# A cross network on one core: other engines for the second layer's sum, and its diagonal product in 64-row halves

**Trace summary.** The page is one execution under the profiler, slowest core; times in us unless marked ns, Lnnn a source line. Parts: engine busy times, 40 slices in busy tenths (PEclk is TensorE's granted clock), DMA queues, the critical chain, the costliest instruction groups (busy, mean ns, idle before and its releaser), DMA issues.

```text
span 1346.8 us, 21658 instructions
## 1 busy us (share of the span) xinstructions
PE 1247.0 (93%) x5752; PEld 985.7 (73%) x5752; DVE 1180.9 (88%) x3489; ACT 862.3 (64%) x2765; POOL 1059.0 (79%) x958
## 2 busy tenths in 40 slices
PE   0079999999999999999999999999999999999997
PEld 0057777787778877787777877788777877788776
DVE  1269999988999899988999889998999889998981
ACT  1137776657766687657676577666876577665772
POOL 7758878888888878888888888888788887655562
PEclk9989999999999999999999999999999999999998
DMA  7752422213222242212422232222422132211000
GB/s 219 171 116 69 91 78 63 72 56 76 58 65 69 62 94 70 68 42 56 95 72 64 57 76 73 52 67 62 99 69 64 47 62 82 72 60 60 7 1 1
DMA packets 146064, 95.54 MB, mean 71 GB/s; under 512 B 110720, under 2 KB 119478, under 8 KB 145510
## 3 DMA queue, kind: packets, MB, share of 16 engines
q1 hardware_dynamic: 134788, 89.01, 23.8%
q0 software_dynamic: 9984, 2.58, 2.8%
q10 hardware_dynamic: 1168, 2.56, 0.5%
HBM read 86.43 MB, written 10.79 MB: 72 GB/s over the span
## 4 chain that ended last, share of the span: by engine, by line
DVE 36%; PE 33%; issue 13%; POOL 11%; ACT 3%; SPq 2%; DMA 1%; DVEq 0%; POOLq 0%; ACTq 0%
DVE scaled_y L625 27%; PE p_y L927 7%; PE p_y L928 7%; PE p_y L929 7%; POOL emb L466 6%; PE p_top L839 5%; DVE prod L570 4%; DVE prod_low L582 4%; ACT scaled_y L699 2%; PE p_cross L828 1%; POOL scaled_y L484 1%; POOL scaled_y L480 1%; ACT x_diag L708 1%; POOL scaled_y L476 1%; PE p_x L908 1%
## 5 line engine op out<-in xcount | busy, mean ns | idle before, releaser
L625 DVE SCALAR_TENSOR_TENSOR scaled_y<-p_y,x0R,scaled_y 128x128 f32<-128x128 f32 x2944 | 803.1, 339 | 72.1 <-PE p_y L929 55.1
L699 ACT ACTIVATE scaled_y<-p_y,x0R 128x128 f32<-128x128 f32 x2048 | 582.6, 377 | 172.2 <-PE p_y L929 163.1
L927 PE MATMUL p_y<-w_high,x_high 128*128 128x512 f32 (+1 forms) x1280 | 551.8, 431 | 21.4 <-DVE scaled_y L625 16.0
L929 PE MATMUL p_y<-w_high,x_low 128*128 128x512 f32 (+1 forms) x1280 | 499.6, 390 | 0.0
L928 PE MATMUL p_y<-w_low,x_high 128*128 128x512 f32 (+1 forms) x1280 | 499.3, 390 | 0.0
L466 POOL DMA_INDIRECT emb<-in_tbl,ids_sb x273 | 287.3, 1052 | 78.2 <-issue 67.9
L927 PEld LDWEIGHTS p_y<-w_high,x_high 128*128 128x128 f32 x1280 | 241.6, 189 | 131.1 <-DVE scaled_y L625 72.5
L677 ACT ACTIVATE prod_high<-prod 128x512 fp32r<-128x512 f32 (+2 forms) x224 | 143.2, 639 | 238.7 <-DVE prod L570 233.1
L929 PEld LDWEIGHTS p_y<-w_high,x_low 128*128 128x128 f32 x1280 | 241.1, 188 | 51.8
L928 PEld LDWEIGHTS p_y<-w_low,x_high 128*128 128x128 f32 x1280 | 243.0, 190 | 44.8
L484 POOL TENSOR_TENSOR scaled_y<-scaled_y 128x512 f32<-128x512 f32 x128 | 192.8, 1506 | 40.7 <-DVE scaled_y L625 27.4
(11 more groups left out here) (58 smaller groups left out, 770.6 us busy)
## 6 DMA issues: line engine op xcount, KB each, us to landing
pair_b<-x_twice SPq DMA_DIRECT2D x32, 702.0 KB
pair_b<-x_twice SPq DMA_DIRECT2D x32, 468.0 KB
pair_a<-x_twice SPq DMA_DIRECT2D x32, 234.0 KB
pair_b<-x_twice SPq DMA_DIRECT2D x32, 234.0 KB
x_twice<-emb SPq DMA_DIRECT2D x64, 78.0 KB, 3.8
emb<-in_tbl,ids_sb POOLq DMA_INDIRECT x273
pair_b<-x_twice SPq DMA_DIRECT2D x32, 88.0 KB
x_rows<-emb_df ACTq DMA_DIRECT2D x8, 312.0 KB, 3.8
```

Of the source, the lines that this page charges most:

```text
L625: dve.scalar_tensor_tensor(total, p_y[k % YBANKS][:, i * P:(i + 1) * P], x0R[:, UG * g + u, f:f + 1], total, ALU.mult, ALU.add).then_inc(s ...
L699: last = act.activation(scaled_y[:, n % RING, a, i, :], p_y[k % YBANKS][:, i * P:(i + 1) * P], ACT.Copy, scale=x0R[:, UG * g + u, BF * b + ...
L927: pe.matmul(bank, x1_high[:, g % 2, columns], high, start=True, stop=False)
L929: pe.matmul(bank, x1_low[:, g % 2, columns], high, start=False, stop=True).then_inc(y_ready, 1)
```

**Timings so far.**

- time, median of 3 runs: 1345.07 us (1343.46 to 1350.25)
- the profiled execution: 1348.6 us, its span 1346.8 us
- TensorE (PE) busy: 1247.0 us, 93% of the span
- VectorE (DVE) busy: 1180.9 us, 88%
- GpSimd (POOL) busy: 1059.0 us, 79%
- ScalarE (ACT) busy: 862.3 us, 64%
- chain that ended last, by engine: DVE 36%, PE 33%, issue 13%, POOL 11%, ACT 3%
- its largest line: DVE scaled_y L625, 27%
- granted TensorE clock over the span: 0.995 of full speed

**Computes.**

```python
for W in (f0, f1, f2):                                  # x0 = xk = e at first
    z = jnp.einsum('bfd,bgd->bfgd', x0, xk).reshape(b, f * g, d)
    cur = jnp.einsum('bpd,pm->bmd', z, W)               # 128 outputs m
    outs.append(cur); xk = cur
z = jnp.sum(jnp.concatenate(outs, axis=1), axis=-1)
h = jnp.concatenate([z, dense_ctx], axis=1)
h = jnp.maximum(h @ W_top1 + b_top1, 0.0)
h = jnp.maximum(h @ W_top2 + b_top2, 0.0)
y = h @ W_top3
```

**Modification.** ScalarE scales 5 of the 10 blocks into five strips instead of 4 (k of even number), and VectorE accumulates the other 5 into the first strip block. GpSimd joins blocks 1 to 4 by 3 additions of 512 columns, and VectorE then sums the 8 strips that are left (blocks 0 and 1) by one reduce (`fold`) into `x2T`; the last unit of all has no join, and one reduce over 20 strips (`fold_last`). The diagonal is held in 4 columns of samples instead of 8: its upper 64 rows carry the first four samples of a unit, its lower 64 rows the last four. Each unit's product becomes two of 64 rows and 160 columns, into different banks, and the four units of a group are multiplied in one go at k = 38 of the next group. Their results lie in the banks `p_cross`, `p_x1` and `p_top`, and ScalarE takes them out by four copies. Layer 3 is multiplied in ten consecutive slots (t = 42 to 51) instead of every second one from 26, and the tower's slots move by a few. `h1`, `h2` and `r3` share their memory with `emb_1`.

```diff
@@ -66,12 +66,13 @@
     BF = 4
     BLOCKS = -(-F // BF)
-    BY_ACT = (0, 3, 5, 7)
+    BY_ACT = (0, 2, 4, 6, 8)
     BY_DVE = tuple(b for b in range(BLOCKS) if b not in BY_ACT)
...
@@ -81,7 +82,8 @@
     GB = UG * BLOCKS
     ACTS = len(BY_ACT)
     SUMS = F - BF * ACTS
-    JOINS = 5
+    JOINS = 3
+    FOLD_AT = 8
     RING = 3
...
@@ -94,14 +96,15 @@
     LAG, COPY_LAG = 1, 1
-    CONTRACT_AT = ((2, 8, 14, 20), (56, 62, 68, 74), (82, 88, 94, 100), (122, 128, 134, 140))
+    CONTRACT_AT = 38
     X0R_COPY_AT = 84
     HALVES = 2
+    CROSS_OUTS = 4
     L3_FIELDS = 4
-    L3_AT = tuple(26 + 2 * i for i in range(-(-F // L3_FIELDS)))
-    TOP1_AT, TOP2_AT, TOP3_AT = (50, 51, 53, 54), (61, 63), 70
-
-    DIAG_AT = ((22, 25, 28, 31), (75, 76, 77, 79), (101, 102, 104, 105), (142, 144, 147, 149))
+    L3_AT = tuple(42 + i for i in range(-(-F // L3_FIELDS)))
+    TOP1_AT, TOP2_AT, TOP3_AT = (56, 57, 59, 60), (65, 67), 72
+
+    DIAG_AT = (6, 12, 18, 24)
     GATHERS_FROM = 10
     PER_UNIT = 3
...
@@ -474,24 +479,13 @@
                 pool.wait_ge(scaled, ACTS * n + 3)
                 pool.tensor_tensor(blocks[:, 1], blocks[:, 1], blocks[:, 2], ALU.add).then_inc(joined, 1)
-
-                pool.wait_ge(scaled, ACTS * n + 4)
-                pool.wait_ge(joined, JOINS * n + 1)
+                pool.wait_ge(scaled, ACTS * n + 5)
+                pool.tensor_tensor(blocks[:, 3], blocks[:, 3], blocks[:, 4], ALU.add).then_inc(joined, 1)
+                if UG * g + u == GATHERS_FROM and has_second_next(c):
+
+                    gather_waits(c + 2)
+                pool.wait_ge(joined, JOINS * n + 2)
                 pool.tensor_tensor(blocks[:, 1], blocks[:, 1], blocks[:, 3], ALU.add).then_inc(joined, 1)
-
-                pool.wait_ge(summed, SUMS * (n + 1))
-                pool.wait_ge(joined, JOINS * n + 2)
-                pool.tensor_tensor(blocks[:, 1], blocks[:, 1], blocks[:, 0], ALU.add).then_inc(joined, 1)
-                pool.wait_ge(joined, JOINS * n + 3)
-                pool.tensor_tensor(blocks[:, 1, 0:2], blocks[:, 1, 0:2], blocks[:, 1, 2:4], ALU.add).then_inc(joined, 1)
-                if UG * g + u == GATHERS_FROM and has_second_next(c):
-
-                    gather_waits(c + 2)
-                pool.wait_ge(joined, JOINS * n + 4)
-
-                wait(pool, cross_summed, UG * (group(c, g) - 1))
-                pool.tensor_tensor(x2T[:, g % 2, u, :], blocks[:, 1, 0, :], blocks[:, 1, 1, :],
-                                   ALU.add).then_inc(joined, 1)
             gather_waits(0)
             gather(0, range(F))
...
@@ -594,6 +589,22 @@
                 dve.reduce_sum(r1_part[:, UG * g:UG * (g + 1), :],
                                p_x1[:].rearrange("p (u j d) -> p u j d", d=D, j=J), AX.X).then_inc(parts_ready, 1)
+            def fold(n):
+
+                g, u = n // UG, n % UG
+                dve.wait_ge(joined, JOINS * (n + 1))
+                wait(dve, cross_summed, g - 1)
+                dve.reduce_sum(x2T[:, g % 2, u, :], scaled_y[:, n % RING, 0:2].rearrange("p a b n -> p n (a b)"),
+                               AX.X).then_inc(folded, 1)
+
+            def fold_last():
+
+                n = U * CHUNKS - 1
+                dve.wait_ge(scaled, ACTS * (n + 1))
+                dve.wait_ge(summed, SUMS * (n + 1))
+                dve.reduce_sum(x2T[:, (GRP - 1) % 2, UG - 1, :], scaled_y[:, n % RING].rearrange("p a b n -> p n (a b)"),
+                               AX.X).then_inc(folded, 1)
+
             def r1_out(c):
...
@@ -638,6 +649,8 @@
                     for k in range(GB):
                         if k % BLOCKS in BY_DVE:
                             sum_block(c, g, k // BLOCKS, k % BLOCKS)
+                        if k % BLOCKS == FOLD_AT and (c or g or k >= BLOCKS):
+                            fold(unit(c, g, k // BLOCKS) - 1)
                         if g == GRP - 1 and k == X1_LOW - 1:
                             r1_out(c)
                         if not is_last(c, g):
...
@@ -649,6 +662,7 @@
                                 x1_in(*after(c, g))
             chunks(dve, body, None)
+            fold_last()
         @block.scalar
         def _(act):
...
@@ -691,7 +705,7 @@
                 act.wait_ge(y_ready, GB * group(c, g) + k + 1)
                 if a == 0:
-                    wait(act, joined, JOINS * (n - RING + 1))
+                    wait(act, folded, n - RING + 1)
                     if g % 2 == 0 and u == 0:
                         act.wait_ge(x0R_in[g // 2], 16 * (c + 1))
@@ -700,27 +714,25 @@
                                           scale=x0R[:, UG * g + u, BF * b + i:BF * b + i + 1])
                 last.then_inc(scaled, 1)
-            def diag(c, g, part):
-                if g % 2 == 0 and part == 0:
-
-                    act.wait_ge(x0R_in[g // 2], 16 * (c + 1))
-                for j in range(J // 4 * part, J // 4 * (part + 1)):
-                    act.activation(x0_diag[:, :, j, :], x0R[:, UG * g:UG * (g + 1), :], ACT.Copy,
-                                   scale=own_sample[:, j:j + 1]).then_inc(diag_ready, 1)
-
-            def cross_out(c, g, units):
-
-                for u in units:
-
-                    act.wait_ge(cross_summed, UG * group(c, g) + u + 1)
-                    at = J * (UG * g + u)
-                    act.activation(cross[:, :, at:at + J],
-                                   p_cross[:, 0:J * FB].rearrange("p (j f) -> p f j", f=FB),
-                                   ACT.Copy).then_inc(cross_ready, 1)
+            def diag(c, g, j):
+                act.activation(x0_diag[:, :, j, :], x0R[:, UG * g:UG * (g + 1), :], ACT.Copy,
+                               scale=own_sample[:, j:j + 1]).then_inc(diag_ready, 1)
+
+            def cross_out(c, g):
+
+                act.wait_ge(cross_summed, group(c, g) + 1)
+                at = J * UG * g
+                to = cross[:, :, at:at + J * UG].rearrange("p f (u h j) -> p h f u j", h=2, j=JH)
+                from_cross, from_x1, from_top = (bank[:, 0:n * JH * FB].rearrange("p (u j f) -> p f u j", u=n, f=FB)
+                                                 for bank, n in ((p_cross, 3), (p_x1, 3), (p_top, 2)))
+                act.activation(to[:, 0, :, 0:3], from_cross, ACT.Copy).then_inc(cross_ready, 1)
+                act.activation(to[:, 1, :, 1:4], from_x1, ACT.Copy).then_inc(cross_ready, 1)
+                act.activation(to[:, 1, :, 0:1], from_top[:, :, 0:1], ACT.Copy).then_inc(cross_ready, 1)
+                act.activation(to[:, 0, :, 3:4], from_top[:, :, 1:2], ACT.Copy).then_inc(cross_ready, 1)
             def r3_out(c):
                 act.wait_ge(top_summed, top_use(c, 0) + 1)
-                act.activation(r3[:], p_top[:, 0:P], ACT.Copy).then_inc(top_evac, 1)
+                act.activation(r3, p_top[:, 0:P], ACT.Copy).then_inc(top_evac, 1)
             def h1_out(c):
                 act.wait_ge(top_summed, top_use(c, 1) + 1)
...
@@ -798,14 +810,16 @@
                                 x1_out(*after(c, g))
                         evacuate(c, t - LAG)
                         rows_out(c, t - COPY_LAG)
-                        if t in DIAG_AT[g]:
-                            diag(c, g, DIAG_AT[g].index(t))
+                        if k in DIAG_AT and (c or g):
+                            diag(*before(c, g), DIAG_AT.index(k))
                 if not (c == 0):
                     act.wait_ge(out_stored, 16 * c)
             def end():
-                cross_out(LASTC, GRP - 1, range(UG))
+                for j in range(JH):
+                    diag(LASTC, GRP - 1, j)
+                cross_out(LASTC, GRP - 1)
                 r3_out(LASTC)
                 h1_out(LASTC)
                 h2_out(LASTC)
...
@@ -815,25 +829,32 @@
         @block.tensor
         def _(pe):
-            def contract(c, g, units):
-
-                for u in units:
-                    n = unit(c, g, u)
-                    if u == 0:
-
-                        pe.wait_ge(diag_ready, J * (group(c, g) + 1))
-
-                    pe.wait_ge(joined, JOINS * (n + 1))
-                    wait(pe, cross_ready, n)
-                    pe.matmul(p_cross[:, 0:J * FB], x2T[:, g % 2, u, :],
-                              x0_diag[:, u, :, :].rearrange("p j f -> p (j f)"),
-                              start=True, stop=True).then_inc(cross_summed, 1)
+            def contract(c, g, l1_of):
+
+                pe.wait_ge(diag_ready, JH * (group(c, g) + 1))
+                pe.wait_ge(folded, unit(c, g, UG - 1) + 1)
+                pe.wait_ge(top_evac, top_use(c, 0))
+                pe.wait_ge(parts_ready, l1_of)
+                wait(pe, cross_ready, CROSS_OUTS * group(c, g))
+                for u, halves in enumerate((((p_cross, 0), (p_top, 0)), ((p_cross, 1), (p_x1, 0)),
+                                            ((p_cross, 2), (p_x1, 1)), ((p_top, 1), (p_x1, 2)))):
+                    for half, (bank, at) in enumerate(halves):
+                        if bank is p_top and half == 0:
+
```

(64 more changed lines are left out.)

**Forecast.** TensorE was taken to bound the groups with layer 3 and the tower, VectorE the others. 1345 - 9 + 4 + 2 = 1342, a little more gain for even ScalarE/VectorE alternation, so 1338 us, range 1314 to 1364.

**After the run.** Change in run time: +8.5%.

The changed kernel takes 1461.01 us (median of 4 runs, 1459.15 to 1464.03) against 1347.2 us of the kernel before in the same comparison (1343.46 to 1350.25). The ratio is 1.0848, 95% interval 1.081 to 1.0886: slower by 114 us. 1338 us was forecast.

A forecast was written before the change was run, and what follows sets the result against it.

The forecast's parts named there:

- The price of the fold: VectorE's fold of 1,024 elements: about 1.13 us against 1.09 us for four scaled sums, +0.04 us a unit, 5 us over 128.
- The reading that VectorE paces the groups without the tower and TensorE the tower's group: Steady state: TensorE sets the pace where layer 3 and the tower share it, VectorE with products and sums in other groups.
- TensorE's gain: Diagonal products cost 69 us in all; overlapping half-rows save up to 34 us, of which some 9 us at best pass on.
- the prediction's two bounds: Half-row diagonal products on TensorE: if the parts overlap, half of 0.54 us a unit goes; if not, nothing.
- 9 us off in the groups that TensorE sets: Only the groups set by TensorE, about a quarter, pass the diagonal's saving on: some 9 us at best.
- The stall that the prediction feared: Contraction in one go waits for VectorE's last reduce; VectorE and ScalarE run dry 0.6 us a group, more in layer 3: 1365 us.
- GpSimd's part: GpSimd, busy 131.94 us of a 154 us chunk, gets lighter and releases nothing that waits; no time was counted.
- ScalarE had the room: ScalarE takes four more scalings, 1.14 us a unit, 18 us a chunk, less the halved diagonal, and has room for them.
- The end: At the kernel's end the four units contract and leave PSUM together: about +2 us.

**Why the prediction was wrong.**

**The main cause.** The time rose by 114 us, from 1347 to 1461. The larger part comes from VectorE's fold, a reduce that steps 512 bytes from element to element and takes 1.98 us a unit in place of four scaled sums of 0.273 us each. With nothing changed but the order in which the fold takes its elements, neighbours in place of steps of 512 bytes, the kernel took 1409 us, 52 less. The new way of summing, put alone into the kernel before, took 1403 us (+56); the old way, put back into the changed kernel, brought it from 1461 to 1382 (-79). The smaller part comes from contracting (multiplying with the diagonal) four units in one go, which drives layer 3 and the tower into a single group: the kernel with the one go, its half-row products and its new slots, but the old sum, is that one of 1382 us (+35). No run parts these three from each other.

**The price of the fold was the step that failed.** The prediction put 1,024 elements at 1.13 us, from a reduce of 512 elements at 0.680 us and an operation of 128 at 0.339 us, and called it a wash against 1.09 us (+0.04 us a unit, 5 us in the working and 4 in its sum). Both of those run over neighbouring elements. With the fold over neighbouring elements it took 1.207 us, so the price per element was nearly right for that case; the step of 512 bytes adds 0.78 us. The Trainium skill, "SBUF — State Buffer", in the section "Door 1: The DMA port swizzle", says that memory has lines of 16 bytes and that an access that crosses to a new line pays. The runs agree with it in direction, 1.98 against 1.21 us; that section gives no size for VectorE, the runs do. The fold was 1.92 to 2.03 us in every instance, and over neighbouring elements 1.20 to 1.22 us. Of the 127 in each kernel 126 and 119 lay beside an addition of GpSimd, and the others took as long, so it is not GpSimd that holds the fold up. The excess is (1.98 - 1.09) x 4 = 3.6 us a group; the groups without the tower grew by 75.9 / 24 = 3.2 us on average.

**Where VectorE sets the time, its excess passes on.** The reading that VectorE paces the groups without the tower and TensorE the tower's group was right for the changed kernel: VectorE is busy 40.23 of 40.88 us in the one and TensorE 48.66 of 48.66 us in the other. For the kernel before it was right for the tower's group alone; in the others TensorE was busy as long as VectorE (36.4 and 36.0 of 37.3 us on average). From 1.98 us to 1.21 us to a copy of 0.42 us the fold shrinks by 99 and then 100 us over 127 units, and the time by 52 and 45 us, about half. Some 22 us of each step fall into the tower's seven groups, which stayed at 48.6 to 48.8 us on average. In the other 24 the fold took 3.1 us a group less each time, VectorE was busy only 2.2 and 2.5 us less, and the groups became 2.0 us shorter. Part of the gap is that VectorE's products and low parts became longer, from 12.3 to 12.8 and 13.2 us a group over the whole trace; the rest stays open.

**TensorE's gain is there and goes nowhere.** The half-row products overlap: four units take 1.29 us in place of 2.16, near the better of the prediction's two bounds, half of it. The Trainium skill, "TensorE: Matmul & The Clock Gate", "Part 3: Packing small matmuls — row/col tiling", says that small products in distinct row groups run concurrently; the trace agrees, with starts 0.01 to 0.04 us apart. But the prediction counted 9 us off in the groups that TensorE sets, and those grew. The products into the tower's bank lay in two groups before, 40 instructions and 90, since layer 3 began in the group ahead, and lie almost all in one after, 4 and 134. Before, part of layer 3 ran in a group that was not set by it: with the one go and the old sum that group lost these products and still took 38.6 us, against 38.4 before (at a granted clock of 0.96 in place of 1.00). Now it can start only after the one go at k = 38, and must be over before the next go, since the go writes into the same bank. So the group went from 44.5 us to between 48.2 and 49.4 us, with the fold at 1.98, 1.21, 1.06 or 0.42 us and with no fold at all: some 4 us in each of 7 groups, 30.0 us in the changed kernel. The products into the tower's bank account for that: 6.2 us more in the group, less the 0.97 us of the go's own that are among them and the 0.87 us that the overlap saves, is 4.4 us (an estimate from the busy times of one chunk). The prediction saw the new slots in the change and did not move their work from one group to the other in its sum.

**The stall that the prediction feared is small.** Its way to 1365 us was that the go waits for VectorE's last reduce and starves the others by 0.6 us a group, and more in the dense layer 3. The wait is there (0.73 us in one case), but with the one go and the sum of before the groups without the tower grew by 0.3 us on average (7.7 us over 24). The dense layer 3 does cost, but not by a stall: TensorE is busy in 48.66 of 48.66 us there.

**GpSimd's part was taken for nothing.** A lighter GpSimd was said to release nothing that waits. In fact VectorE's operations with two operands in SBUF are held up by GpSimd's additions: of the 32 low parts of 102 rows in the changed kernel, the 8 with no such addition beside them took 0.74 us, the 24 others 1.62 us. With the new sum alone, products and low parts together took 216 us in 19.5 groups, 11.1 us a group, against 12.2 us before. In the changed kernel they took 12.2 us again, since low parts that took 0.708 and 0.791 us with the new sum alone fell onto GpSimd's additions and took 1.177 and 1.393 us. This bears on the 23 us by which the whole change (114 us) exceeds its two halves (56 + 35). By the spans of the three traces 12 of them lie in the groups without the tower, 6 in the tower's and 4 behind the last reduce. The held-up low parts, 1.1 us a group, are long enough for the first 12; no run moved those additions alone, so that share is argued from the traces and not shown, and the 6 stay open.

**ScalarE and the end.** ScalarE had the room, as said: in 800 us of the changed kernel TensorE's loads waited 3.2 us for its scaling. The end was put at +2 us and took 6.0 us more, with a last reduce over 2,560 elements of 4.44 us in it.

**What to carry to other kernels.**

Price a reduce by the step between its elements, not only by their number: take the price from a row with the same access pattern, or lay the strips so that the summed elements are neighbours. When work moves to other slots, redo the sum of each stage by the engine that sets it; a product that costs little in a stage with room costs its full length in one without. A gain on an engine counts only in the stages which that engine sets.

**What the runs showed of the hardware that was not expected.**

An addition of 128 columns on VectorE took 0.29 us alone, 1.27 us in the median with an addition of GpSimd beside it, and up to 3.02 us when two lay over it, while a reduce of 1,024 elements with one operand in SBUF kept its 1.92 to 2.03 us throughout. The Trainium skill, "SBUF — State Buffer", in the section "SBUF: two separate sides", has it that an operation of VectorE with two SBUF inputs and one of GpSimd shut each other out for a whole instruction; the trace agrees, with the longest one ending 0.16 us after GpSimd's second addition. So three short additions in place of one slow reduce made the kernel slower still, 1545 against 1461 us. One operand in SBUF is not always safe, though: a copy of one 128-column strip on VectorE took 0.21 to 0.22 us in the 36 cases with no addition of GpSimd beside it and up to 1.98 us in the other 91. TensorE's granted clock over the span fell from 0.995 to 0.973, with 0.96 in the groups in which it waited for VectorE and 1.00 in the tower's group shown, where it was never idle (means of its two levels, 2.4 and 1.2 GHz); what that cost was not tried.
